# Mixture of experts and block attention on one core: gates multiplied in late, and projections regrouped

## The edit

The gate is no longer a column of the dispatched row. The row has 512 columns, all 32 scatters are issued with no wait between them, tile by tile with both choices, and the rows that the experts store are without gates (`proj_b` is added whole to each: the two gates of a token sum to 1). In `back`, ScalarE multiplies each gathered pair of rows by its gates (32 instructions of 128x512) before GpSimd adds them. The first four transposes of `front` take four banks instead of two.

In `back`, the three projections of a step stand together at the end of the step, on three banks, one of which is also the bank of the output products. The orders of TensorE, ScalarE and VectorE within a step change with it, and GpSimd scales the probabilities one step further ahead.

```diff
-ROW = DM + 1
...
-S_BANKS, PT_BANKS, PV_BANK, FILL_BANKS, OUT_BANK = (0, 1), (4, 5), 6, (2, 3), 7
+S_BANKS, PT_BANKS, PV_BANK, FILL_BANKS, OUT_BANK = (0, 1), (4, 5), 6, (3, 7, 2), 2
...
-        T_BANKS, CONV_BANKS, LT_BANKS = (3, 4), (0, 5, 7), (1, 2)
+        T_BANKS, CONV_BANKS, LT_BANKS = (3, 4, 1, 2), (0, 5, 7), (1, 2)
...
+        def t_bank(i):
+            return banks[T_BANKS[i if i < TPB else i % 2]]
...
             pool.wait_ge(routed, 1)
-            for k in range(TOPK):
-
-                if k:
-                    pool.wait_ge(sent, 16 * NT * k)
-                g.tensor_copy(xb[:, :, DM], gates[:, k, :]).then_inc(gate_placed, 1)
-                pool.wait_ge(gate_placed, k + 1)
-                for i in range(NT):
+            for i in range(NT):
+                for k in range(TOPK):
                     g.indirect_dma_start(xg_d[:, :],
                                          bass.IndirectOffsetOnAxis(ap=slot[:, k, i:i + 1].bitcast(U32), axis=0),
                                          xb[:, i, :], None).then_inc(sent, 16)
...
             def transpose_x(i):
                 pe.wait_ge(xn_ready, i + 1)
-                if i >= 2:
+                if i >= TPB:
                     pe.wait_ge(x_lo, i - 1)
-                bank = banks[T_BANKS[i % 2]]
+                bank = t_bank(i)
...
             def hi_xT(n):
                 a.wait_ge(xT_done, n)
                 s.activation(xTh[:], tX[:].rearrange("p (c t) -> p c t", c=DC), ACT.Copy).then_inc(xT_hi, 1)
-                s.activation(t["tile_gates"][:, bass.ds(n - 1, 1)], xrow[:, DM:ROW], ACT.Copy).then_inc(gate_kept, 1)
-                a.wait_ge(gate_kept, n)
...
             def biased_y(n):
 
                 d.wait_ge(y_done, n)
-                d.wait_ge(gate_kept, n)
                 if not isinstance(n, int) or n > 1:
                     d.wait_ge(y_stored, (n - 1) * 16)
-                v.scalar_tensor_tensor(ysb[:], yP[:], t["tile_gates"][:, bass.ds(n - 1, 1)], t["half_pjb"][:],
-                                       ALU.mult, ALU.add).then_inc(y_copied, 1)
+                v.tensor_tensor(ysb[:], yP[:], t["pjb"][:], ALU.add).then_inc(y_copied, 1)
...
+        def fill_bank(p):
+            return FILL_BANKS[(p - AHEAD) % 3]
...
+        def evacuated(eng, p):
+            j = p % TRIPLES
+            if j >= 2 * GP:
+                eng.wait_ge(v_ready, v_count(p))
+            elif j % 2:
+                eng.wait_ge(k_ready, q_count(p))
+            else:
+                eng.wait_ge(q_ready, q_count(p))
...
             def add(n, k):
-                pool.wait_ge(gathered[n % 2][k], 16 * (n // 2 + 1))
+                pool.wait_ge(weighed, 2 * n + k + 1)
...
             scale(0)
+            scale(1)
             for st in range(STEPS):
                 n, k = st // 2, st % 2
-                if st + 1 < STEPS:
-                    scale(st + 1)
+                if st + 2 < STEPS:
+                    scale(st + 2)
                 if n + 1 < NT:
                     gather(n + 1, k)
                 add(n, k)
...
+                if p >= 3:
+                    evacuated(pe, p - 3)
+                if fill_bank(p) == OUT_BANK and p >= AHEAD:
+                    wo, outs = at_step((p - AHEAD) // 3)
+                    if wo is not None:
+                        pe.wait_ge(att_ready, wo + 1)
+                    if outs is not None:
+                        pe.wait_ge(out_ready, outs + 1)
...
+            def last_triple(g):
+                p = triple_at(g, 2)
+                if p is not None:
+                    evacuated(pe, p)
+
             def mix(n):
                 b, k = n // TPB, n % TPB
                 pe.wait_ge(oT_ready, 8 * b + TPB + k + 1)
+                if n <= 3 * TPB:
+                    last_triple(wo_step(n) - 1)
...
             def widen(n):
                 pe.wait_ge(att_ready, n + 1)
+                if n < 3 * TPB:
+                    last_triple(wo_step(n))
...
-            for p in range(TRIPLES + 2, AHEAD):
+            for p in range(TRIPLES + 2, AHEAD - 3):
                 project(p)
             transpose_p(0)
+            for p in range(AHEAD - 3, AHEAD):
+                project(p)
             for g in range(STEPS):
                 wo, outs = at_step(g)
+                values(g)
+                if outs is not None:
+                    widen(outs)
+                if wo is not None:
+                    mix(wo)
                 if g + 3 < STEPS:
                     scores(g + 3)
-                if outs is not None:
-                    widen(outs)
-                if triple_at(g, 0) is not None:
-                    project(triple_at(g, 0))
-                values(g)
-                if triple_at(g, 1) is not None:
-                    project(triple_at(g, 1))
-                if wo is not None:
-                    mix(wo)
                 if g + 1 < STEPS:
                     transpose_p(g + 1)
-                if triple_at(g, 2) is not None:
-                    project(triple_at(g, 2))
+                for place in range(3):
+                    if triple_at(g, place) is not None:
+                        project(triple_at(g, place))
...
+            def weigh(n, k):
+                a.wait_ge(gathered[n % 2][k], 16 * (n // 2 + 1))
+                sc.activation(ye[:, n % 2, k, :], ye[:, n % 2, k, :], ACT.Copy, scale=gates[:, k, n:n + 1]).then_inc(weighed, 1)
...
-            for p in range(TRIPLES + 1, AHEAD):
+            for p in range(TRIPLES + 1, AHEAD - 1):
                 q_copy(p)
             exps(1, 1)
             for g in range(STEPS):
-                outs = at_step(g)[1]
-                if outs is not None:
-                    mixed(outs)
+                wo = at_step(g)[0]
+                q_copy(triple_at(g - 1, 2))
                 if g + 2 < STEPS:
                     exps(g + 2, 0)
-                q_copy(triple_at(g, 0))
                 oT_copy(g)
                 if g + 2 < STEPS:
                     exps(g + 2, 1)
+                if wo is not None:
+                    mixed(wo)
+                weigh(g // 2, g % 2)
+                q_copy(triple_at(g, 0))
                 q_copy(triple_at(g, 1))
-                q_copy(triple_at(g, 2))
-            mixed(NT - 2)
             mixed(NT - 1)
...
-            for p in range(TRIPLES + 2, AHEAD):
+            for p in range(TRIPLES + 2, AHEAD - 3):
                 kv_copy(p)
             max_scores(2)
+            pT_copy(0)
+            inverse(1)
+            kv_copy(AHEAD - 3)
             for g in range(STEPS):
                 outs = at_step(g)[1]
-                pT_copy(g)
-                if g + 1 < STEPS:
-                    inverse(g + 1)
-                if g:
-                    kv_copy(triple_at(g - 1, 2))
+                kv_copy(triple_at(g - 1, 1))
+                kv_copy(triple_at(g - 1, 2))
+                if outs is not None:
+                    finish(outs)
                 if g + 3 < STEPS:
                     mask_scores(g + 3)
-                kv_copy(triple_at(g, 0))
+                if g + 1 < STEPS:
+                    pT_copy(g + 1)
+                if g + 2 < STEPS:
+                    inverse(g + 2)
                 if g + 3 < STEPS:
                     max_scores(g + 3)
-                if outs is not None:
-                    finish(outs)
-                kv_copy(triple_at(g, 1))
+                kv_copy(triple_at(g, 0))
```

More of the change, by code:

```diff
@@ L101, in build @@
 def build(nc, x, conv_w, columns, wq, wk, wv, bv, wo, proj_w, proj_b, gate, experts, out):
-    xg_d = nc.dram_tensor("dispatched_rows", [ROWS, ROW], F32, kind="Internal").ap()
+    xg_d = nc.dram_tensor("dispatched_rows", [ROWS, DM], F32, kind="Internal").ap()
     y_d = nc.dram_tensor("expert_rows", [SLOTS, DM], F32, kind="Internal").ap()
@@ L116, in build @@
             y_slot=keep("y_slot", [P, TOPK, NT], I32),
-            tile_gates=keep("tile_gates", [P, EXPERT_TILES]),
+            gates=keep("gates", [P, TOPK, NT]),
             tile_waits=keep("tile_waits", [1, EXPERT_TILES], I32),
@@ L122, in build @@
             columns=keep("columns_s", [P, COLUMNS]),
-            half_pjb=keep("half_pjb", [P, DM]),
+            pjb=keep("pjb", [P, DM]),
             qkv0=keep("qkv0", [P, PROJ, 2, LEN], F32R),
@@ L147, in build @@
         t["qkv_stored"] = [sem(f"qkv_stored{b}") for b in range(BATCH)]
-        t["small_loaded"] = sem("small_loaded")
+        t["small_loaded"], t["pjb_loaded"] = sem("small_loaded"), sem("pjb_loaded")
         t["qkv_loaded"] = [sem(f"qkv_loaded{b}") for b in range(BATCH)]
@@ L164, in sem @@
             return ctx.enter_context(nc.semaphore(name))
-        ident, mask, y_slot = t["ident"], t["mask"], t["y_slot"]
+        ident, mask, y_slot, gates = t["ident"], t["mask"], t["y_slot"], t["gates"]
         tile_waits, tile_slots, tile_rows, released = t["tile_waits"], t["tile_slots"], t["tile_rows"], t["released"]
-        T_BANKS, CONV_BANKS, LT_BANKS = (3, 4), (0, 5, 7), (1, 2)
```

(46 more changed lines are left out.)

## The computation

```python
xn = _layernorm(x)
x = x + attention(xn) + ffn(xn)

# attention, blocks of 128 tokens, 16 heads of 64
q, k, v = split(conv1d(xn, conv_w, 3 taps, 512 -> 384) + conv_b)
qh, kh, vh = q @ wq + bq, k @ wk + bk, v @ wv
p = softmax(where(causal, (qh / 8) @ kh.T, -1e9))
out = ((p @ vh) @ wo + bo) @ proj_w + proj_b

# ffn, 8 experts, width 800, two of them for each token
probs = softmax(xn @ gate_w.T)
top_vals, top_idx = top_k(probs, 2);  top_vals /= sum(top_vals)
y = sum over the two of top_vals * ((silu(xn @ w1.T) * (xn @ w3.T)) @ w2.T)
```

## Baseline

| | before |
|---|---|
| median of 3 runs | 997.4 us (992.6 to 999.19) |
| profiled execution: time, span | 994.07 us, 992.1 us |
| TensorE busy over the span | 911.3 us (92%) |
| VectorE, ScalarE, GpSimd busy | 402.4, 283.5, 406.3 us |
| `front`, to the start of the experts | about 0 to 178 us |
| first, last scatter issued | 92.3, 156.8 us |
| DMA traffic in 115 to 120, 165 to 170, 170 to 175 us | 377, 176, 34 GB/s |
| end of the last matmul of the convolution | about 142.5 us |
| TensorE waits for the first rows of the table (L789) | 41.3 us |
| `experts_block` | about 178 to 760 us |
| `back` | about 760 to 992 us |
| probabilities from bank to buffer, VectorE (L1296) | 1.28 us for the two of a step |
| a 128x512 copy on ScalarE (L1228) | 0.60 us |

### One profiled run, no edit

How to read it: one execution, slowest core, us unless ns; L and a number is a source line. 1 busy time by engine, 2 the same in 40 slices (tenths; PEclk the granted TensorE clock), 3 DMA queues, 4 the chain that set the end, 5 groups by cost and what they waited for, 6 DMA issues and landing times. The chain is left out here.

```text
span 992.1 us, 17360 instructions
## 1 busy us (share of the span) xinstructions
PE 911.3 (92%) x5448; PEld 795.9 (80%) x5449; DVE 402.4 (41%) x786; ACT 283.5 (29%) x880; POOL 406.3 (41%) x260
## 2 busy tenths in 40 slices
PE   3899970499999999999999999999997899999997
PEld 3688850499999999999999999999995677777775
DVE  6556100522222222232222222222323788777783
ACT  2221000511211121112112111211112586666763
POOL 1002432092570660754805729040000376665574
PEclk9999995699999999999999999999999999999999
DMA  7003999253251351441512515261101032422222
GB/s 287 1 1 102 311 194 204 73 185 114 80 187 42 104 165 41 136 142 66 197 57 87 180 42 181 71 216 42 32 21 43 12 118 76 138 71 81 85 87 85
DMA packets 37348, 108.04 MB, mean 109 GB/s; under 512 B 4544, under 2 KB 5568, under 8 KB 37312
## 3 DMA queue, kind: packets, MB, share of 16 engines
q1 hardware_dynamic: 19760, 65.58, 21.1%
q0 software_dynamic: 6320, 21.52, 8.0%
q10 hardware_dynamic: 11232, 20.47, 6.3%
HBM read 77.64 MB, written 29.91 MB: 108 GB/s over the span
## 5 line engine op out<-in xcount | busy, mean ns | idle before, releaser
L65 PE MATMUL bank<-whi,xTh 128*128 x624 | 219.7, 352 | 3.8 <-DVE xTl L942 3.8
L67 PE MATMUL bank<-whi,xTl 128*128 x624 | 216.2, 346 | 0.0
L66 PE MATMUL bank<-wlo,xTh 128*128 x624 | 215.5, 345 | 0.0
L883 ACT ACTIVATE silu<-bank 128x384 f32<-128x384 f32 x78 | 39.3, 504 | 437.7 <-PE bank L67 437.7
L693 POOL CAST whi<-shared 128x1536 fp32r<-128x1536 f32 (+2 forms) x49 | 67.5, 1377 | 235.0 <-PE bank L824 196.2
L700 POOL TENSOR_TENSOR wlo<-shared,whi 128x1536 fp32r<-128x1536 f32 (+1 forms) x42 | 151.2, 3599 | 3.4
L65 PEld LDWEIGHTS bank<-whi,xTh 128*128 128x128 f32 x624 | 118.8, 190 | 6.2 <-issue 4.5
L66 PEld LDWEIGHTS bank<-wlo,xTh 128*128 128x128 f32 x624 | 118.7, 190 | 2.0
L67 PEld LDWEIGHTS bank<-whi,xTl 128*128 128x128 f32 x624 | 118.4, 190 | 0.6
L937 DVE TENSOR_TENSOR act<-silu,bank 128x384 f32<-128x384 f32 x78 | 43.0, 551 | 158.5 <-PE bank L811 158.5
L1220 ACT ACTIVATE s<-s,nmax 128x128 f32<-128x128 f32 x256 | 98.9, 391 | 4.1 <-DVE nmax L1287 4.1
(11 more groups left out here) (189 smaller groups left out, 1448.0 us busy)
## 6 DMA issues: line engine op xcount, KB each, us to landing
shared<-in_experts SPq DMA_DIRECT2D x28, 768.0 KB, 4.4
shared<-in_experts SPq DMA_DIRECT2D x14, 832.0 KB, 4.4
xrow<-dispatched_rows ACTq DMA_DIRECT2D x39, 256.5 KB, 2.7
expert_rows<-ysb ACTq DMA_DIRECT2D x39, 256.0 KB, 2.0
qkv_parts<-staged SPq DMA_DIRECT2D x9, 512.0 KB, 24.4
qkv<-qkv_parts POOLq DMA_DIRECT2D x3, 1536.0 KB, 7.2
res<-in_x SPq DMA_DIRECT2D x16, 256.0 KB, 2.6
out<-res SPq DMA_DIRECT2D x16, 256.0 KB, 2.0
```

Source lines behind the costliest of these rows:

```text
L65: nc.tensor.matmul(out, hi, rhi, start=first, stop=False)
L66: nc.tensor.matmul(out, hi, rlo, start=False, stop=False)
L67: return nc.tensor.matmul(out, lo, rhi, start=False, stop=last)
L883: s.activation(silu[:, f0:f0 + f], (hA1, hB1)[part][:, 0:f], ACT.Silu).then_inc((siluA, siluB)[part], 1)
```

## A guess before measuring

The prediction took the dispatch to set the time between first stage and experts, and TensorE to be fully busy in the attention. It summed 997.4 - 19 - 1 - 2 = 975 us, range 964 to 986 us.

## On the chip

Run time went down by 1.2%.

| | before | after |
|---|---|---|
| median | 995.05 us (992.6 to 999.19) | 983.71 us (982.76 to 984.55) |
| profiled execution: time, span | 994.07, 992.1 us | 982.76, 980.7 us |
| start of the run to the issue of the first table read | 178.4 us | 145.3 us (-33.2) |
| from there to the first matmul of the attention | 579.5 us | 581.9 us (+2.4) |
| from there to the end | 234.2 us | 253.6 us (+19.4) |

The ratio of after to before is 0.9882, with a 95% interval of 0.984 to 0.9923. The median of before here is taken over 4 runs, one more than in the table ahead of the change. The three stretches are cut at the first read of the dispatched table (178.41 and 145.25 us) and at the first projection of `back` (757.89 and 727.11 us). They add up to the difference of the two spans, 11.4 us: the first stage gained far more than that, and the attention gave 19 us back.

A forecast was written before the change was run, and what follows sets the result against it.

The forecast's parts named there:

- 20 were forecast: First stage: last dispatched row landing 19 us earlier, plus about 1 us from four transpose banks at the start.
- a gain of 2: Attention: 7 us saved by grouped projections, less some 4 us of longer gaps and 1 us of bank waits.
- The change drops the wait ... 19 us less.: Dispatch before the experts: without GpSimd's 24.4 us wait, the last row lands near 152 us instead of 171.
- Some 16 us more on ScalarE for the gates fit.: Attention: ScalarE, busy 67%, was said to have room for some 16 us of gate work.
- Two of three save perhaps 0.3 us a step.: Attention projections on TensorE: 0.87 us alone, about 0.7 in a row; 7 us saved over 25 steps.
- I take 1 us for new bank waits.: Attention: an allowance of 1 us lost to new bank waits, set against the projections' saving.
- The gap ahead of the values near the end: Attention after projections run out: transposes right before the next values widen the 0.57 us gap to about 1.4, some 4 us.
- The four transpose banks at the start: Start of the first stage: four banks for the transposes give about 1 us.
- The rival to this (a slower kernel, about 1,015 us): Attention: VectorE's probability copies make TensorE wait some 1.3 us in each of 31 steps, 40 us; slower given 0.03.

## Afterwards

### Why the forecast fell in its range, and where its reasons failed

The forecast was 975 us (964 to 986), and 983.71 us were measured. The time lay in the range by luck, because two misses went against each other: the first stage gained 33.2 us where 20 were forecast, and the attention lost 19.4 us where a gain of 2 was. The main cause of the gain is the step of the dispatched rows: at 2048 bytes in place of 2052, the DMA engines ran at 408 to 423 GB/s while the table was filled, against a mean of 254 before, and the first read of it was issued 33.2 us earlier. It is the step and not the narrower row: with rows padded to 2112 bytes the kernel took 981.52 us. The attention's new order then gave 19.4 us back.

- **"The change drops the wait ... 19 us less."** The size was too small, and the cause was wrong. The forecast took the wait of 24.4 us between the two passes of scatters for the price. It wasn't: with one pass and rows of 513 columns the table was first read at 179.7 us, against 178.4 us before, and the kernel took 1016.19 us; with two passes and rows of 512 columns it was read at 146.7 us and the kernel took 984.58 us. The wait only stood where the table would have been waited for anyway, for writes that kept the DMA engines full. The step that failed is the reading of one row: a DMA share of 1.04 at 158 GB/s was taken for room that the second pass could fill. Full engines at a low rate meant here that each byte was dear, and issuing more transfers sooner did not make them cheaper.
- **The removed gate column was read as a detail of where the gate is multiplied.** Its 4 bytes are 0.2% of a row, but they set the step of the rows in the table. The Trainium skill (DMA: Bandwidth & Descriptors, section Specifications) names a ceiling of 435 GB/s of the fabric between the DMA engines and the on-chip memory. The trace agrees: 408 to 423 GB/s in the stretches of 5 us between 100 and 135 us with rows of 512 columns, close under it. With rows of 2052 bytes, issuing the scatters sooner did not shorten this stage; faster bytes did, and a step of 2048 or 2112 bytes made them so.
- **"Some 16 us more on ScalarE for the gates fit."** This held. With the old order of the attention and the gates on ScalarE, the attention took 234.2 us, as before, and the kernel 964.64 us.
- **"Two of three save perhaps 0.3 us a step."** The saving on TensorE is there (2.25 us for three in a row, against 0.87 for one alone): over the attention TensorE was busy 216.9 us instead of 222.5, as the profile models it. It was eaten by the waits below.
- **"I take 1 us for new bank waits."** This term was mis-sized by more than ten times. The third projection of a row shares its bank with the output products, and these stand at the start of the next step, when VectorE has only just come to copy the row. TensorE waited 16.8 us ahead of them between 770 and 920 us, and 19.3 us over the whole attention, where the kernel before has no such wait. With the shared bank given to the first projection instead, these waits fell to 5.7 us and the whole kernel to 970.78 us; in the old order with a bank of its own for the output it took 964.64 us. The busy share of VectorE (80% in the attention of the kernel before) said that it had time enough, not that it had it at that point of the step.
- **The gap ahead of the values near the end** grew from 0.57 to 1.43 us, about as forecast. All waits ahead of the values came to 8.6 us, against 3.3 before: 5.3 us more, where about 4 were forecast.
- **The four transpose banks at the start** were forecast at 1 us. The low part of the first convolution weights started 1.06 us earlier (16.22 us against 17.28), but over the six profiles with four banks the first scatter was issued between 90.6 and 92.9 us, against 92.3 before, and the last matmul of the convolution ended between 141.1 and 143.4 us, against 142.5: no gain is shown at the end of the stage.
- **The rival to this (a slower kernel, about 1,015 us)** had TensorE wait in every step for the copied probabilities. As long as there were projections, that copy ended under them, and only the steps near the end waited for it (the 8.6 us above); it was the copy of the projections themselves that TensorE waited for.

From the first table read to the first matmul of the attention the changed kernel took 2.4 us longer; the cause of that stays open.

### What to carry to other kernels

Read the DMA share and the GB/s together: in these runs a full share at a low rate meant dear transfers, so look at the step and the start of the rows that are written before looking at who waits for them, and keep a table's rows at a round step even if that costs padding (rows of 2112 bytes ran like 2048). When two uses share a bank, give it to the producer that is copied out first and as far as possible from the next user; a share of busy time does not say where in the step the copy comes. And undo a change in halves: the part that was kept for its gain, the regrouped order, cost 19 us, and the part that seemed incidental, the row's last 4 bytes, gained 33.

### What the runs showed of the hardware

While a table in device memory was filled in rows of 2052 bytes, the DMA engines were slow, and transfers beside it were late. The stores of the convolution's results, whose own rows weren't touched, landed after 24.4 us in the median before, after 5.8 us with rows of 512 columns and after 8.2 us with 528; with 513 columns in one pass it was 39.9 us. They are issued on the same queue as the stores of zeros into the table, so this may be no more than standing behind these. From the lists of DMA issues, first of the run with 513 columns, then of the changed kernel:

```profile
xrow<-dispatched_rows ACTq DMA_DIRECT2D x39, 256.5 KB, 2.7
...
qkv_parts<-staged SPq DMA_DIRECT2D x9, 512.0 KB, 39.9
```

```profile
xrow<-dispatched_rows ACTq DMA_DIRECT2D x39, 256.0 KB, 2.7
...
qkv_parts<-staged SPq DMA_DIRECT2D x9, 512.0 KB, 5.8
```

Reading the same rows back took 2.7 us for 128 of them in either case, and 2.7 us with 528 columns too. The Trainium skill (DMA: Bandwidth & Descriptors, section How a descriptor splits into AXI transactions) says that a read which does not start on a multiple of 256 bytes fetches bytes that it doesn't use. In these runs the reads show no difference at 0.1 us, and a smaller one would not be seen; it was the filling of the table that paid. Nor were the slow rows cut into more packets: the profiles count 6320 and 19760 on the two queues that fill the table with 512, 513 and 528 columns alike. The runs don't tell which is to blame, the start of a row off a multiple of 64 bytes or its last 4 bytes alone, nor on which end: the rows that the scatters read on the chip had the same step of 2052 bytes as those in the table. Nor do they tell whether the scatters or the stores of zeros suffer more.
